# A recurrence behind a modulated product on one core: a new order of the beginning, and the last block's Wx products in two parts

## The edit

The second part of x block 0 is loaded after the first part has landed, and block 1 after W0 has landed. The zero products are 26 instead of 12. The bias is transposed earlier. VectorE's list up to the first step has another order: the maximum of block 2 is taken in quarters, two of them after the first step; the maximum of Wx comes before the low halves of W0. On TensorE all 16 Wx chunks of block 0 come before the sum that waits for the maximum of Wx. The Wx products of block 31 are made for steps 0 to 11 in block 30, as before, and for steps 12 to 15 as a "block 32" between the steps of block 31, five tiles a step, with their own bias additions and transposes.

```diff
+        LATE_AT = [6, 7, 8, 10]
...
+        LATE = STEPS - QT
+
+        def steps_of(m):
+            return slice(0, STEPS) if m < NB - 1 else slice(0, LATE) if m == NB - 1 else slice(LATE, STEPS)
...
-            for half in range(2):
+            def load_first(half):
                 at = HALF * half
...
+            load_first(0)
             sp.wait_ge(bias_clear, 1)
             sp.dma_start(bias_r[0:128:G, :], bias.rearrange("(j c) -> j c", j=NJ)).then_inc(bias_in, DMA)
-
             sp.wait_ge(x_half[0], NJ * DMA)
+            load_first(1)
+            sp.wait_ge(w0_in, NJ * DMA)
             load(1)
...
+                    if n == NB - 1 and t in LATE_AT:
+                        add_bias(NB, LATE_AT.index(t))
...
+                    if n == NB - 1 and t in LATE_AT:
+                        turn_xwb(NB, LATE_AT.index(t))
+
+                    first = n == 0
+                    if first and t == 0:
+                        max_quarter(2, 2)
+                        max_quarter(2, 3)
+                        top_fold(2)
...
+            turn_x(0, 2)
+            turn_x(0, 3)
+            for c in range(NC):
+                scale_x0(1, c)
             dve.wait_ge(dem_summed, 1)
             nc.vector.tensor_scalar(dem_s[:, :], sum_ps[:, 0:128], EPS, None, ALU.add).then_inc(dem_step, 1)
             top_turn(0, 2, wtop_step, 1 + NC)
-            turn_x(0, 2)
             top_groups(0, 2, wtop_step, 2 + NC)
-            turn_x(0, 3)
-            for c in range(NC):
-                scale_x0(1, c)
             dve.wait_ge(dem_root, 1)
...
+            dve.wait_ge(bias_in, DMA)
+            nc.vector.transpose(bias_t[:, :, :].rearrange("p c b -> p (c b)"), bias_r[:, :]).then_inc(bias_done, 1)
             dve.wait_ge(dem_step, 4)
...
-            for k in range(NC):
-                low_w0(k)
...
             top_wx()
             top_turn(2, 3, wxtop_step, 1)
+            low_w0(0)
             top_groups(2, 3, wxtop_step, 2)
+            low_w0(1)
             turn_xwb(0, 0)
+            low_w0(2)
+            turn_xwb(0, 1)
+            low_w0(3)
+            turn_xwb(0, 2)
+            turn_xwb(0, 3)
+            seed(0, 0)
             w_held(2, 3, wxtop_step, 2)
             w_power(2, 3, wxtop_step, 4)
             w_up(2, 3, wxtop_step, 5)
-            turn_xwb(0, 1)
             xw_down_of(1)
-            turn_xwb(0, 2)
-            turn_xwb(0, 3)
-            seed(0, 0)
-            max_block(2)
-            top_fold(2)
+            max_quarter(2, 0)
+            max_quarter(2, 1)
...
-                    tile(ps, wx_lo, x1_hi[:, k], c, k, k == 0, False)
+                    tile(ps, wx_lo, x1_hi[:, k, at], c, k, k == 0, False)
...
+            LATE_PASSES = 5
...
+                if n == NB - 1:
+                    yield from xw_chunks(NB)
...
-                    while filled < PASSES and next(products, True) is None:
+                    while filled < (PASSES if n < NB - 1 else LATE_PASSES) and next(products, True) is None:
...
-            for _ in range(12):
+            for _ in range(26):
...
+            first_xw = xw_chunks(0)
+            for _ in range(2):
+                next(first_xw)
             top_sum(1)
-            first_xw = xw_chunks(0)
-            for _ in range(12):
-                next(first_xw)
+            for _ in first_xw:
+                pass
             pe.wait_ge(xheld_done, 1)
             w_sum(2, 3, wxtop_step, 3)
-            for _ in first_xw:
-                pass
```

More of the change, by code:

```diff
@@ L214, in maxed, with cols_of, size_of, x_block @@
         def maxed(m):
-            return m if m <= 2 else 2 + HALF + STEPS * (m - 3)
+            return m if m <= 1 else 1 + NQ if m == 2 else 1 + NQ + HALF + STEPS * (m - 3)
+        LATE = STEPS - QT
+        def steps_of(m):
+            return slice(0, STEPS) if m < NB - 1 else slice(0, LATE) if m == NB - 1 else slice(LATE, STEPS)
+        def cols_of(m):
+            return slice(B * steps_of(m).start, B * steps_of(m).stop)
+        def size_of(m):
+            return cols_of(m).stop - cols_of(m).start
+        def x_block(m):
+            return min(m, NB - 1)
         def h_rows(q):
@@ L346, in add_bias @@
                     return
+                size, held = size_of(m), x_block(m)
                 if c == 0:
-                    act.wait_ge(xw_down_done, m)
-                nc.scalar.activation(xwb_t[:, c % 2], xw_ps[c % 3][:, :], ACT.Identity, bias=bias_t[:, c, 0:1],
-                                     scale=xw_down[:, m % 2:m % 2 + 1]).then_inc(xwb_done, 1)
+                    act.wait_ge(xw_down_done, held)
+                nc.scalar.activation(xwb_t[:, c % 2, 0:size], xw_ps[c % 3][:, 0:size], ACT.Identity, bias=bias_t[:, c, 0:1],
+                                     scale=xw_down[:, held % 2:held % 2 + 1]).then_inc(xwb_done, 1)
             def window(n):
@@ L498, in max_steps, with max_quarter @@
                                         apply_absolute_value=True).then_inc(x_maxed, 1)
+            def max_quarter(m, q):
+                if q == 0:
+                    wait_loaded(dve, m)
+                    dve.wait_ge(xtop_folded, m - 1)
+                nc.vector.tensor_reduce(xmax[:, QT * q:QT * q + QT], x_in[:, m % NX, QT * q:QT * q + QT], AXIS.X, ALU.max,
+                                        apply_absolute_value=True).then_inc(x_maxed, 1)
             def max_block(m):
@@ L576, in turn_xwb @@
                 dve.wait_ge(xwb_done, NC * m + c + 1)
-                nc.vector.transpose(xwb[:, m % 2, :, G * c:G * c + G],
-                                    xwb_t[:, c % 2].rearrange("p (t b) -> p t b", b=B)).then_inc(xwb_turned, 1)
+                nc.vector.transpose(xwb[:, x_block(m) % 2, steps_of(m), G * c:G * c + G],
+                                    xwb_t[:, c % 2, 0:size_of(m)].rearrange("p (t b) -> p t b", b=B)).then_inc(xwb_turned, 1)
             def turn_x1(m, q):
@@ L590, in seed @@
                     dve.wait_ge(xwb_turned, NC * n + NC)
+                if n == NB - 1 and t == LATE:
+                    dve.wait_ge(xwb_turned, NC * NB + NC)
                 if STEPS * n + t < 2:
@@ L626, in window @@
                         turn_xwb(nxt, t - 11)
+                    if n == NB - 1 and t in LATE_AT:
[5 more added lines that the diff above has]
+                        top_fold(2)
                     if live(ahead):
-                        if t == 0:
+                        if t == (1 if first else 0):
                             top_spread(ahead)
@@ L631, in window @@
                             top_done(ahead)
-                        if t == 3:
+                        if t == (4 if first else 3):
                             top_hold(ahead)
@@ L736, in _ @@
             dem_mult(dem_q, dem_0, dem_q, 5)
+            w_held(0, 2, wtop_step, 1)
             dve.wait_ge(dem_step, 6)
             nc.vector.transpose(dem[:, :, :].rearrange("p c b -> p (c b)"), dem_q[:, :]).then_inc(dem_step, 1)
-            w_held(0, 2, wtop_step, 1)
             w_power(0, 2, wtop_step, 4 + NC)
+            dve.wait_ge(dem_step, 7)
+            scale_y(0, 0)
             w_up(0, 2, wtop_step, 5 + NC)
-            dve.wait_ge(dem_step, 7)
             nc.vector.tensor_scalar(dem_n[:, :, :].rearrange("p c b -> p (c b)"),
@@ L748, in _ @@
                                     2.0 ** -(W_UP + 1), ALU.mult, ALU.mult).then_inc(ys_done, 1)
+            scale_y(0, 1)
             max_block(1)
-            scale_y(0, 0)
+            scale_y(0, 2)
             top_fold(1)
-            scale_y(0, 1)
+            turn_x(1, 0)
             top_spread(1)
-            scale_y(0, 2)
+            scale_y(0, 3)
             top_done(1)
-            scale_y(0, 3)
-            turn_x(1, 0)
+            turn_x(1, 1)
+            turn_x(1, 2)
             top_hold(1)
-            turn_x(1, 1)
+            turn_x(1, 3)
             top_power(1)
-            turn_x(1, 2)
             x1_up_of(1)
-            turn_x(1, 3)
             dve.wait_ge(ys_done, 3)
             ys_scale(1)
-            for k in range(NC):
-                low_w0(k)
-            dve.wait_ge(bias_in, DMA)
-            nc.vector.transpose(bias_t[:, :, :].rearrange("p c b -> p (c b)"), bias_r[:, :]).then_inc(bias_done, 1)
             dve.wait_ge(dem_step, 8)
@@ L836, in xw_chunks @@
                 for c, k in XW_PARTS:
-                    ps = xw_ps[c % 3]
+                    ps, at = xw_ps[c % 3][:, 0:size_of(m)], cols_of(m)
                     if k == 0:
@@ L852, in xw_chunks @@
                     if c == 0:
-                        pe.wait_ge(x1_hi_done, NC * (m - 1) + k + 1)
+                        pe.wait_ge(x1_hi_done, NC * (x_block(m) - 1) + k + 1)
                         if m == 1:
                             pe.wait_ge(wx_lo_done, k + 1)
-                    tile(ps, wx_lo, x1_hi[:, k], c, k, k == 0, False)
+                    tile(ps, wx_lo, x1_hi[:, k, at], c, k, k == 0, False)
                     yield
```

(10 more changed lines are left out.)

## What the kernel has to compute

```python
# x: (32, 512, 512), cond: (32, 512), all float32
ys = cond * (1.0 / np.sqrt(512))
d = rsqrt(einsum('bi,io->bo', ys * ys, W0 * W0) + 1e-8)
x = x + einsum('bsi,io->bso', x * ys[:, None, :], W0) * d[:, None, :]
xw = einsum('ntd,dh->nth', x, Wx) + b
# over the 512 positions of the sequence, from h = cond:
h = tanh(xw_t + h @ Wh)
out = x + hs
```

## The kernel as it stood

| | before |
|---|---|
| time, median of 3 | 1156.61 us |
| profiled execution, its time | 1156.89 us |
| its span | 1154.8 us |
| TensorE products busy | 1141.2 us (99%) |
| VectorE busy | 727.5 us (63%) |
| ScalarE busy | 507.1 us (44%) |
| GpSimd busy | 772.2 us (67%) |
| chain that ended last | PE 94%, DVE 3%, POOL 1%, ACT 1%, DMA 1% |

### One profiled run, no edit

The page is one execution under the profiler, slowest core; times in us unless marked ns, Lnnn a source line. Parts: engine busy times, 40 slices in busy tenths (PEclk is TensorE's granted clock), DMA queues, the critical chain, the costliest instruction groups (busy, mean ns, idle before and its releaser), DMA issues.

```text
span 1154.8 us, 65950 instructions
## 1 busy us (share of the span) xinstructions
PE 1141.2 (99%) x29092; PEld 906.2 (78%) x29092; DVE 727.5 (63%) x2830; ACT 507.1 (44%) x1545; POOL 772.2 (67%) x637
## 2 busy tenths in 40 slices
PE   7999999999999999999999999999999999999998
PEld 4578888888888888888888888888888888888875
DVE  6766666666666666666666666666666666665543
ACT  2444444445444445444445444445444445344431
POOL 1687666777667777667777667777667777667731
PEclk8999999999999999999999999999999999999999
DMA  9422222222222222222222222222222222211111
GB/s 200 79 58 63 65 56 66 68 68 64 61 58 65 66 71 63 63 59 63 70 69 61 63 60 61 71 68 61 67 58 59 72 69 61 65 33 40 40 34 45
DMA packets 148909, 74.60 MB, mean 65 GB/s; under 512 B 15884, under 2 KB 147088, under 8 KB 148624
## 3 DMA queue, kind: packets, MB, share of 16 engines
q1 hardware_dynamic: 147672, 69.16, 24.3%
q10 hardware_dynamic: 952, 1.23, 0.5%
HBM read 36.77 MB, written 33.55 MB: 61 GB/s over the span
## 4 chain that ended last, share of the span: by engine, by line
PE 94%; DVE 3%; POOL 1%; ACT 1%; DMA 1%; issue 0%; ACTq 0%; DVEq 0%
PE z L875 38%; PE xw_ps L799 28%; PE y_ps L799 27%; POOL x_t L408 1%; DMA w_sb<-in_L_cond_weight_dram 1%; DVE h_t L613 1%; DVE xmax L503 0%; ACT w_sb L321 0%; DVE w_lo L709 0%; POOL x_lo L412 0%; DVE x_t L482 0%; ACT x_hi L335 0%; ACT x_s L338 0%; POOL wx_lo L402 0%; DVE wtop_c L680 0%
## 5 line engine op out<-in xcount | busy, mean ns | idle before, releaser
L875 PE MATMUL z<-wh_sb,h_t 128*32 128x128 f32 x16384 | 554.8, 273 | 1.8 <-DVE h_t L613 0.7
L875 PEld LDWEIGHTS z<-wh_sb,h_t 128*32 128x32 f32 x16384 | 493.7, 110 | 74.8 <-issue 9.0
L613 DVE STREAM_TRANSPOSE h_t<-w_sb 128x64 f32<-128x64 f32 x1022 | 189.7, 224 | 406.5 <-ACT w_sb L321 406.5
L321 ACT ACTIVATE w_sb<-z 128x64 f32<-128x64 f32 x1024 | 173.4, 221 | 584.2 <-PE z L875 580.9
L412 POOL TENSOR_TENSOR x_lo<-x_s,x_hi 128x512 f16<-128x512 f32 x124 | 144.3, 1164 | 179.4 <-ACT x_s L338 179.4
L408 POOL TENSOR_TENSOR x_t<-yd,x_t 128x512 f32<-128x512 f32 x128 | 163.5, 1278 | 119.7 <-DVE yd L572 119.6
L799 PE MATMUL y_ps<-xs_hi,w_hi 128*32 128x512 f16 x2176 | 224.8, 379 | 0.0
L432 POOL TENSOR_TENSOR o_r<-w_sb,xs 128x512 f32<-128x512 f32 x128 | 164.8, 1298 | 69.6 <-ACT w_sb L321 61.0
L799 PE MATMUL xw_ps<-x_hi,wx_lo 128*32 128x512 f16 x1984 | 211.3, 379 | 0.0
L799 PE MATMUL xw_ps<-x_hi,wx_hi 128*32 128x512 f16 x1984 | 211.3, 379 | 0.0
L799 PE MATMUL xw_ps<-x_lo,wx_hi 128*32 128x512 f16 x1984 | 211.3, 379 | 0.0
(11 more groups left out here) (83 smaller groups left out, 887.6 us busy)
## 6 DMA issues: line engine op xcount, KB each, us to landing
out_dram<-o_r SPq DMA_DIRECT2D x508, 64.0 KB, 1.8
x_in<-in_x_dram SPq DMA_DIRECT2D x448, 64.0 KB, 2.2
x_in<-in_x_dram SPq DMA_DIRECT2D x12, 256.0 KB, 7.3
x_in<-in_x_dram SPq DMA_DIRECT2D x8, 128.0 KB, 6.3
w_sb<-in_L_cond_weight_dram ACTq DMA_DIRECT2D x4, 256.0 KB, 6.5
wx_sb<-in_L_cond_Wx_dram SPq DMA_DIRECT2D x4, 256.0 KB, 8.1
wh_sb<-in_L_cond_Wh_dram SPq DMA_DIRECT2D x4, 256.0 KB, 7.2
out_dram<-o_r SPq DMA_DIRECT2D x3, 48.0 KB
```

Of the source, the lines that this page charges most:

```text
L321: nc.scalar.activation(h_rows(t // QT)[:, row + at:row + at + PW], z[t % 2][:, at:at + PW], ACT.Tanh).then_inc(h_done, 1)
L613: nc.vector.transpose(h_t[:, t, PC * part:PC * part + PC].rearrange("p c b -> p (c b)"), h_rows(t // QT)[:, row:row + PW]).then_inc(h_turn ...
L875: mm = nc.tensor.matmul(z[t % 2][G * j:G * j + G, 0:128], h_t[:, (t - 1) % STEPS, k], wh_sb[:, k, 128 * j:128 * j + 128], start=False, sto ...
```

## Expected

TensorE was taken to bound the kernel nearly everywhere, except at the two ends, where the change acts. Beginning 4.4 us net plus end 2.6 us made 7.0 us off 1156.6: 1149.6 us, range 1147.0 to 1152.6.

## Timing with the edit

Change in run time: -0.29%.

The changed kernel takes 1154.06 us (median of 9 runs, 1151.70 to 1154.76), the kernel before on the same chip 1157.04 us (median of 9): 3.0 us less, where 7.0 us were forecast. The ratio of the mean times is 0.9971 (95% interval 0.9963 to 0.998), 0.29% faster. The time lies above the stated range. The nine times fall into two groups, three at 1151.7 to 1152.2 us and six at 1153.9 to 1154.8 us. The profiled execution took 1153.87 us and belongs to the upper group.

The account below looks back on a forecast made before the run.

Parts of the forecast that it names:

- The end: Block 30: eight steps' Wx stretches of 1.30 us each lose a quarter, 2.6 us; the products moved to block 31 cost nothing.
- The fear that the clock would fall there: Block 31: less TensorE work halves its clock, ten steps pay some 0.9 us each; about 1163 us with lost beginning; slower 0.04.
- The clock at the start: First products: 26 zero products keep the clock up until the weight comes, halving 3.35 us; about 1.7 us saved.
- W0's arrival: Start: the first weight, no longer sharing DMA engines with x's second part and block 1, lands 1.2 us earlier than 11.57.
- The sums and the Wx products without a pause: Beginning, on TensorE: earlier demodulation sums and Wx products not pausing for the weight's maximum save some 2 us more.
- What is given back behind the seed: Before the first tanh: ScalarE meets the two halves of Wx just ahead of it, giving back about 0.6 us.

## Afterwards

### Why the forecast was wrong

Two marks of the traces are used here: the seed, VectorE's copy that starts the first step of the recurrence, and step 9 of block 0, from which on the chain is TensorE's in both kernels.

**Main cause of the measured outcome.** The 3.0 us come mostly from the end. With the split of the last block's Wx products alone the kernel took 1154.67 us against 1156.93, 2.3 us less. The new beginning brought step 9 forward by only 0.6 us in the profiled execution (66.64 instead of 67.26 us), because the first products still ran at half clock and 1.14 us were lost again behind the seed. It can give more: with the new beginning alone the kernel took 1154.61 us in the median, with seven of ten executions at 1154.1 to 1154.9 us, and in the profiled one of these, with the clock up, step 9 came 2.7 us earlier than before.

**The end (forecast 2.6 us) was right.** Eight stretches of Wx products went from 1.30 to 0.97 us, and the step from 2.17 to about 1.85 us, just above the 1.78 us that the recurrence's own latency takes. The products moved into block 31 cost next to nothing: its steps stayed at 1.78 us, one at 1.86, with the clock at 1.00. The fear that the clock would fall there found nothing.

**The clock at the start (forecast 1.7 us) is the step that failed.** The forecast rested on 26 zero products keeping the clock up until W0 comes, without working out when they would end. In the profiled execution they ended at 8.44 us, TensorE stood idle for 2.41 us, and the first 32 records took 3.35 us at a granted clock of 0.51, as before: the term gave nothing. In an execution of the kernel with the new beginning and without the split of the last block, they ended at 9.38 us and the idle time was 1.44 us; there the first products ran at 1.00 and the seed came 2.1 us earlier (42.49 instead of 44.61 us). The price was sized rightly: from the first of these 32 records to the product behind them it was 1.73 us there and 3.39 us in the changed kernel. What was missed is that the moment at which the pace of the zero products doubles moves from one execution to the next (3.86, 3.85, 5.52, 5.96, 7.22 and 7.22 us in the six profiles with the new beginning), and with it their end. This fits the two groups of times, about 2.3 us apart: most executions of the changed kernel were in the group with the loss, three of nine in the other, at about 1152.0 us, where 1149.6 us were forecast; what is missing there lies in the terms below. Only profiled executions show the clock of the stretch; for the others there is the mean over the span, 1.000 in the three and 0.998 to 0.999 in the six, so for them it is an inference. In the kernels with one more edit this mean parts the groups less cleanly: with the paced zero products it was 0.999 at 1152.09 and at 1155.14 us. The Trainium skill ("TensorE: Matmul & The Clock Gate", "What's actually happening") says of the number of slow products at the start that it is "run-variable"; the six times above agree.

**W0's arrival (forecast 1.2 us) was right in kind, too large in size:** 0.8 us (10.76 instead of 11.57). It varies between executions, yet ScalarE's first use of W0 came at 10.75 to 11.38 us in the six profiles with the new beginning and at 11.59 and 11.96 us in the two with the old one.

**The sums and the Wx products without a pause (forecast 2 us more) gave half.** Up to the seed the profiled execution won 1.76 us, 0.8 of it from W0, so 0.96 us are left for these. TensorE no longer waits for the maximum of Wx (1.06 us before), but a stop of 0.84 us appeared in its chain at 24.83 us that no wait in the profile explains. In the profile of the new beginning alone, which has the clock at 1.00 and not this stop, the same remainder is 1.4 us (3.88 up to the seed, less 0.84 for W0 and 1.66 for the clock).

**What is given back behind the seed (forecast 0.6 us) was 1.14 us.** Seed to step 9 took 20.89 us before and 22.03 after. The sum for the maximum of Wx had moved behind all Wx products and its scale behind the seed, so ScalarE, in order, began the halves of Wx 1.55 us late and took the first tanh after them. With that sum put back early the same interval was 20.84 us, step 9 came 1.16 us earlier and the kernel took 1152.13 us. The mechanism was named, its size halved: ScalarE's lateness costs all steps up to step 9, and nothing up to there takes it back.

**Both losses together.** With five more zero products, issued as VectorE's first operations on x end, and with the sum put back early, the kernel took 1151.70 us in the median, and the profiled execution, in which no gap was left ahead of W0, 1150.99 us, 3.4 us earlier at step 9 than the changed kernel. Of the 4.0 us between the forecast 7.0 and the measured 3.0, the terms account for 3.8: 1.7 in the clock, 0.4 in W0's arrival, 1.0 in the sums, 0.5 behind the seed and 0.2 at the end.

**What stays open.** That the low clock costs is measured; what brings it is not parted. In the six profiles a late doubling of the pace and a short idle time go together: where the pace doubled at 5.96 us or later the first products ran at 1.00, where it doubled earlier they did not, or not throughout. In two profiles in which it doubled at 3.86 and 3.85 us, the stretch from 10.8 to 11.5 us reads 0.54 in both, although in one of them TensorE had begun paced zero products at 10.40 us. No profile has an early doubling with the gap filled, so the idle time as the cause is argued. Runs near 1156 us occur with the paced products too (one of six, one of ten); no profile caught one. The stop of TensorE has no releaser in the trace; it is 0.84, 0.42 and 0.63 us in the three profiles of the new beginning in which the clock was low, and is missing in the three with 1.00.

### What to carry to other kernels

Products of zeros that are to keep the clock up have to last until about when the data arrives (here 1.44 us of idle time went with a clock of 1.00, 2.41 us with 0.51), and both ends move: the clock's rise by over 3 us here (3.86 to 7.22), and W0's arrival by 0.6 us (ScalarE's first use of it at 10.75 to 11.38), so that 26 of them left a gap of 2.4 us in one execution, and 36 overran W0 by more than 1 us in another. When work is reordered on one engine, look at what the next engine in order does with the late result: moving one small sum behind 3.5 us of products cost 1.2 us through ScalarE's list, and the recurrence gave none of it back. Where a time falls into groups, a profile tells of its own group only.

### What was not expected of the hardware

- The granted clock column read 1.00 from 0 to 3.8 us of the changed kernel, while 24 records of zero products took 2.46 us (103 ns each); the 84 counted in the next stretch took 4.64 us (55 ns each) under the same 1.00. At the very start the pace of the products tells more than the column.
- VectorE's small scaling of ys (`ys_n`, 128x128) took 0.28 us in the kernel before, with GpSimd idle, and 1.30 us after the change, where it started at 23.76 us beside a sum on GpSimd that ran from 23.60 to 24.97 us. `dem_b` likewise: 0.24 us before, 1.28 us from 32.88 us, beside a GpSimd product that began at 32.80. The Trainium skill ("SBUF — State Buffer", "Who interferes with whom") says that VectorE in a two-port mode and GpSimd contend for one pair of ports, and that the second fully blocks until the first is done; the ends, 25.06 and 24.97 us, agree. That these scalings run in such a mode no row shows. `ys_n` took 1.30 to 1.32 us in all six profiles with the new order, and 0.28 us in both with the old one; no run changed this overlap alone.
- The idle time of TensorE ahead of the first products and their clock, by profile: 2.41 us and 0.51 (the changed kernel), 1.44 us and 1.00 (without the split of the last block), no gap and 1.00 (with 36 zero products, and with paced ones and the early sum of Wx). Between 1.44 and 2.41 us lie two profiles: with the early sum of Wx the stretch reads 0.72 after an idle time of 2.13 us, its first 16 records taking 1.07 us and the next 16 1.85; with paced zero products alone it reads 0.51, after an idle time of 1.96 us that ended 0.4 us ahead of it. The idle time alone does not order these.
